# Post-norm attention and FFN layer on 8 cores: two own chunks projected together, and the statistics of the last down set cut into steps

## The diff under test

In the first stage chunk 1 is loaded right behind chunk 0 and the first MiB of Wq, ahead of the rest of Wq. K and V of chunk 0 and of chunk 1 are made first; then, for each of the 16 column tiles of Wq, Q of chunk 0 and Q of chunk 1 follow each other. Chunks 4, 3 and 2 come next, then 5, 6 and 7; the 16 tiles of Q of chunk 2 are split in two halves, behind the K and V of chunk 2 and of chunk 5. The slots and the waits of the loads follow the new order, and the first `prep` loads wait for V of all eight chunks instead of six. The input row 0 for the first layernorm goes to another place in SBUF (once `wkv`) and is loaded at head 8 of the attention loop instead of head 15.

In the last down set the statistics of rows 0, 4, 1, 5 and of rows 2, 6 are no longer made in one piece at the end of a group: their aggregation and seed come after the second product of the next group, and one Newton step after each of the fourth, fifth and sixth. Those of rows 3 and 7 stay in one piece at the end. ScalarE normalises both halves of the first six rows and one half of the last two; VectorE, which had normalised one half of all eight at the end, keeps the other half of the last two. The order of the stores follows.

```diff
--- before.py
+++ after.py
@@ -21,8 +21,10 @@
 EPS = 1e-5
 MAGIC = 1597463007.0
 
-CHUNKS = [0, 4, 1, 5, 2, 6, 7, 3]
-CSLOT = [0, 3, 2, 3, 0, 3, 2, 1]
+CHUNKS = [0, 1, 4, 3, 2, 5, 6, 7]
+CSLOT = [0, 2, 3, 1, 0, 3, 2, 3]
+QSEQ = [(c, f) for f in range(16) for c in (0, 1)] + [(2, f) for f in range(16)]
+QPART = {1: (0, 32), 4: (32, 40), 5: (40, 48)}
 
 NPREP = 32
 NHALF = 2 * NPREP
@@ -36,6 +38,7 @@
 ROW_ORDER = (4, 5, 6, 7, 0, 1, 2, 3)
 TAIL_ROWS = (0, 4, 1, 5, 2, 6, 3, 7)
 TAIL_STAT = (0, 4, 6)
+TAIL_ACT = 6
 
 SEM_NAMES = (
     ["d_wkv%d" % j for j in range(4)] + ["d_wo%d" % j for j in range(4)]
@@ -189,7 +192,7 @@
             if row >= 14:
                 o = 2048 + (row % 2) * 2048
                 return QHYf[:, o + a:o + c]
-            o = 4096 + (row % 2) * 2048
+            o = 8192 if row == 0 else 4096 + (row % 2) * 2048
             return PXf[:, o + a:o + c]
 
         Y1B = PX[:, 20480:22528]
@@ -326,22 +329,21 @@
                 e.dma_start(PX[:, j * 2048:(j + 1) * 2048],
                             xt_h[0:128, j * 2048:(j + 1) * 2048]).then_inc(S["d_xf%d" % j], 16)
             e.dma_start(WB[:, 0:2048], wq_h[0:128, 0:2048]).then_inc(S["d_wq0"], 16)
+            chunk(1, 2)
             e.dma_start(WB[:, 2048:4096], wq_h[0:128, 2048:4096]).then_inc(S["d_wq0b"], 16)
             for j in range(1, 8):
                 e.dma_start(WB[:, j * 4096:(j + 1) * 4096],
                             wq_h[j * 128:(j + 1) * 128, :]).then_inc(S["d_wq%d" % j], 16)
             chunk(4, 3)
-            chunk(1, 2)
             chunk(3, 1)
-            e.wait_ge(S["s_q"], 16)
+            e.wait_ge(S["s_q"], 32)
             chunk(2, 0)
-            e.wait_ge(S["s_v"], 2)
+            e.wait_ge(S["s_v"], 3)
             chunk(5, 3)
-            e.wait_ge(S["s_v"], 4)
-            e.wait_ge(S["s_q"], 32)
-            chunk(6, 3)
-            chunk(7, 2)
+            chunk(6, 2)
             e.wait_ge(S["s_v"], 6)
+            chunk(7, 3)
+            e.wait_ge(S["s_v"], 8)
             prep_load(0)
             prep_load(1)
             for hu in range(NHALF):
@@ -444,11 +446,11 @@
                 dst = QHY[:, b * 8192 + h * 512: b * 8192 + (h + 1) * 512]
                 e.dma_start_transpose(dst.rearrange("p (g t) -> p g t", g=4), ost(idx, 0, 512)
                                       ).then_inc(S["d_oT%d" % (idx % 4)], 16)
+                if idx == 8:
+                    e.dma_start(r1(0, 0, 2048), xn_h[0:128, :]).then_inc(S["d_x0"], 16)
                 if idx == 15:
                     e.wait_ge(S["s_q"], 64)
-                    for row in range(2):
-                        e.dma_start(r1(row, 0, 2048), xn_h[row * 128:(row + 1) * 128, :]
-                                    ).then_inc(S["d_x%d" % row], 16)
+                    e.dma_start(r1(1, 0, 2048), xn_h[128:256, :]).then_inc(S["d_x1"], 16)
                 if idx >= 20 and idx % 4 == 0:
                     row_out((idx - 20) // 4)
             row_out(11)
@@ -512,10 +514,15 @@
             e.wait_ge(S["d_out3"], 32)
             r_load(1, 3)
             for i, tt in enumerate(TAIL_ROWS):
-                e.wait_ge(S["s_yn"], 16 + i + 1)
-                y_store(1, tt, 0)
-                e.wait_ge(S["s_yl"], i + 1)
-                y_store(1, tt, 1)
+                if i < TAIL_ACT:
+                    for dcp in range(2):
+                        e.wait_ge(S["s_yn"], 16 + 2 * i + dcp + 1)
+                        y_store(1, tt, dcp)
+                else:
+                    e.wait_ge(S["s_yl"], i - TAIL_ACT + 1)
+                    y_store(1, tt, 1)
+                    e.wait_ge(S["s_yn"], 16 + TAIL_ACT + i + 1)
+                    y_store(1, tt, 0)
             for tt in range(8):
                 e.wait_ge(S["d_out%d" % tt], 64)
 
@@ -544,19 +551,18 @@
                                       xc(slot, i)[:, j * 128:(j + 1) * 128], wkv(i, 1),
                                       start=(i == 0), stop=(i == KT - 1))
                 mm.then_inc(S["s_v"], 1)
-                if c < 3:
-                    for f in range(16):
-                        gq = c * 16 + f
-                        if c == 0 and f == 1:
-                            e.wait_ge(S["d_wq0b"], 16)
-                        elif c == 0 and f % 2 == 0:
-                            e.wait_ge(S["d_wq%d" % (f // 2)], 16)
-                        if gq >= 4:
-                            e.wait_ge(S["s_qf"], gq - 3)
-                        for i in range(KT):
-                            mm = e.matmul(bank[gq % 4], wq(f, i), xc(slot, i),
-                                          start=(i == 0), stop=(i == KT - 1))
-                        mm.then_inc(S["s_q"], 1)
+                for gq in range(*QPART.get(ci, (0, 0))):
+                    qc, f = QSEQ[gq]
+                    if qc == 0 and f == 1:
+                        e.wait_ge(S["d_wq0b"], 16)
+                    elif qc == 0 and f % 2 == 0:
+                        e.wait_ge(S["d_wq%d" % (f // 2)], 16)
+                    if gq >= 4:
+                        e.wait_ge(S["s_qf"], gq - 3)
+                    for i in range(KT):
+                        mm = e.matmul(bank[gq % 4], wq(f, i), xc((0, 2, 0)[qc], i),
+                                      start=(i == 0), stop=(i == KT - 1))
+                    mm.then_inc(S["s_q"], 1)
 
             e.wait_ge(S["s_kf"], 8)
             e.wait_ge(S["s_vf"], 8)
@@ -850,14 +856,16 @@
                 if i in TAIL_STAT:
                     e.wait_ge(S["s_rst2"], 3 + TAIL_STAT.index(i))
                 normalize(tt, 0)
+                if i < TAIL_ACT:
+                    normalize(tt, 1)
 
         @block.vector
         def _(e):
             e.memset(AP(VB, 128, [[32 * VST, 128], [VST, 32], [1, 1]]), 1.0).then_inc(S["s_ones"], 1)
             nw = [0]
 
-            def newton(var, y, n):
-                ve, ti, t = NVE[:, 0:n], NTI[:, 0:n], NTT[:, 0:n]
+            def newton_seed(var, y, n):
+                ve, ti = NVE[:, 0:n], NTI[:, 0:n]
                 e.tensor_scalar(ve, var, EPS, None, ALU.add).then_inc(S["s_nw"], 1)
                 nw[0] += 1
                 e.wait_ge(S["s_nw"], nw[0])
@@ -868,18 +876,25 @@
...
+
+            def newton_step(y, n):
+                ve, t = NVE[:, 0:n], NTT[:, 0:n]
+                e.wait_ge(S["s_nw"], nw[0])
+                e.tensor_tensor(t, y, y, ALU.mult).then_inc(S["s_nw"], 1)
...
+                e.scalar_tensor_tensor(t, t, -0.5, ve, ALU.mult, ALU.mult
+                                       ).then_inc(S["s_nw"], 1)
...
+                e.scalar_tensor_tensor(y, t, 1.5, y, ALU.add, ALU.mult
+                                       ).then_inc(S["s_nw"], 1)
+                nw[0] += 1
+
+            def newton(var, y, n):
+                newton_seed(var, y, n)
                 for _ in range(3):
...
+                    newton_step(y, n)
                 e.wait_ge(S["s_nw"], nw[0])
 
@@ -923,11 +938,10 @@
                 e.wait_ge(S["s_v"], ci + 1)
                 e.tensor_copy(AP(VB, c * 4 * VST, [[32 * VST, 128], [VST, 4], [1, 128]]),
                               AP(oa1, 0, [[512, 128], [128, 4], [1, 128]])).then_inc(S["s_vf"], 1)
-                if c < 3:
-                    for f in range(16):
-                        gq = c * 16 + f
-                        e.wait_ge(S["s_q"], gq + 1)
-                        e.tensor_copy(qhy(c, f, 0, 512), bank[gq % 4]).then_inc(S["s_qf"], 1)
+                for gq in range(*QPART.get(ci, (0, 0))):
+                    qc, f = QSEQ[gq]
+                    e.wait_ge(S["s_q"], gq + 1)
+                    e.tensor_copy(qhy(qc, f, 0, 512), bank[gq % 4]).then_inc(S["s_qf"], 1)
 
             def ln_row(row):
                 e.wait_ge(S["s_bn"], 4 * (row + 1))
@@ -1111,25 +1125,44 @@
                 e.bn_stats(BN2[:, o:o + 6], rt(n2, tt, half)).then_inc(S["s_bn2"], 1)
                 nb[0] += 1
 
-            def rows_stat(blk, rows, done):
-                rows = list(rows)
+            def stat_ap(t, w, o, rows):
+                c0 = col(rows[0])
+                return AP(t, w * c0 + o, [[8 * w, 128], [w * (col(rows[1]) - c0), len(rows)]])
+
+            def stat_aggr(blk, rows, done):
                 e.wait_ge(S["s_bn2"], nb[0])
                 for tt in rows:
                     c = col(tt)
                     e.bn_aggr(MV2[:, 2 * c:2 * c + 2], BN2[:, tt * 24:(tt + 1) * 24]
                               ).then_inc(S["s_ag2"], 1)
                 e.wait_ge(S["s_ag2"], blk * 8 + done)
-                t0, n = col(rows[0]), len(rows)
-                st = col(rows[1]) - t0
-
-                def v(t, w, o):
-                    return AP(t, w * t0 + o, [[8 * w, 128], [w * st, n]])
-
                 e.wait_ge(S["s_rst2"], nr[0])
-                newton(v(MV2, 2, 1), v(RS2, 1, 0), n)
-                e.scalar_tensor_tensor(v(NM2, 1, 0), v(MV2, 2, 0), -1.0, v(RS2, 1, 0),
-                                       ALU.mult, ALU.mult).then_inc(S["s_rst2"], 1)
+
```

(62 more changed lines are left out.)

## The program it belongs to

```python
x = L0_attn_Q_input                       # (4, 4096, 2048) float32
# attention: 16 query heads of 128, one shared K head and one shared V head, no mask
Q = (x @ Wq).reshape(b, s, 16, 128);  K = x @ Wk;  V = x @ Wv
attn = softmax(einsum('bshd,btd->bhst', Q, K) / sqrt(128))
out  = einsum('bhst,btd->bshd', attn, V).reshape(b, s, 2048) @ Wo
x = layernorm(x + out)
# feed-forward, hidden 8192
gated = silu(x @ w_gate.T) * (x @ w_up.T)
x = layernorm(x + gated @ w_down.T)       # both layernorms without scale and shift, eps 1e-5
```

## The kernel as it stood

| | us |
|---|---|
| time, median of 3 runs | 4141.85 |
| lowest and highest of them | 4057.28, 4145.66 |
| the profiled execution: its time | 3852.33 |
| its span on the slowest core (core 1) | 3850.7 |
| TensorE busy in it | 3749.5 (97%) |
| VectorE busy in it | 2103.0 (55%) |
| ScalarE busy in it | 1297.8 (34%) |
| GpSimd busy in it | 304.6 (8%) |
| mean granted TensorE clock, cores 0 to 7 | 0.992 to 0.994 |
| moved by its DMA queues | 506.41 MB, mean 132 GB/s |

### Profiler output for the unedited kernel

The page is one execution under the profiler, slowest core; times in us unless marked ns, Lnnn a source line. Parts: engine busy times, 40 slices in busy tenths (PEclk is TensorE's granted clock), DMA queues, the critical chain, the costliest instruction groups (busy, mean ns, idle before and its releaser), DMA issues.

```text
span 3850.7 us, 63810 instructions; the slowest of 8 cores (3830.1 to 3850.7 us)
## 1 busy us (share of the span) xinstructions
PE 3749.5 (97%) x23680; PEld 1962.2 (51%) x23680; DVE 2103.0 (55%) x3327; ACT 1297.8 (34%) x1434; POOL 304.6 (8%) x535
## 2 busy tenths in 40 slices
PE   7999999999999999999999999999999999999995
PEld 3456666666666654444444444444444444444442
DVE  1123323333333356776675676687676676676675
ACT  0039989999999941101101101101200100100100
POOL 1001100000000000000000000000000000000000
PEclk9999999999999999999999999999999999999997
DMA  9625574455455349775555555577954555554462
GB/s 159 102 68 158 132 184 144 136 161 153 135 162 154 97 117 200 151 202 88 87 147 93 88 148 93 88 214 158 200 142 97 88 138 103 87 138 101 86 174 88
DMA packets 166587, 506.41 MB, mean 132 GB/s; under 512 B 80144, under 2 KB 80144, under 8 KB 134672
## 3 DMA queue, kind: packets, MB, share of 16 engines
q0 software_dynamic: 78512, 395.35, 46.0%
q1 hardware_dynamic: 87776, 106.98, 9.7%
HBM read 596.64 MB, written 91.23 MB: 179 GB/s over the span
## 4 chain that ended last, share of the span: by engine, by line
PE 90%; DMA 4%; DVE 3%; issue 1%; SPq 1%; ACT 0%; POOL 0%; DVEq 0%; another core or an unknown queue 0%; POOLq 0%; ACTq 0%
PE stB L690 14%; PE oa L690 13%; PE stA L690 11%; PE oa L573 9%; PE stA L623 6%; PE stB L623 6%; PE stA L701 4%; PE stB L701 4%; PE wop L610 4%; PE oa L701 4%; PE oy L583 3%; PE stB L557 2%; PE oy L701 2%; PE wop L701 2%; PE stA L557 2%; PE wop L594 1%
## 5 line engine op out<-in xcount | busy, mean ns | idle before, releaser
L573 PEld LDWEIGHTS oa<-VB,PX 128*128 128x128 bf16 x6144 | 433.1, 98 | 242.6 <-issue 2.0
L813 ACT ACTIVATE PX<-stA 128x1024 bf16<-128x1024 f32 x512 | 524.2, 1024 | 51.1 <-PE stA L623 21.1
L813 ACT ACTIVATE PX<-stB 128x1024 bf16<-128x1024 f32 x512 | 524.0, 1023 | 49.9 <-PE stB L623 22.2
L828 ACT ACTIVATE PX<-stA 128x512 f32<-128x512 f32 x64 | 38.2, 597 | 1455.2 <-PE stA L690 1455.2
L573 PE MATMUL oa<-VB,PX 128*128 128x129 bf16 x6144 | 516.2, 220 | 0.2 <-ACT PX L813 0.2
L623 PE MATMUL stA<-QHY,KB 128*128 128x512 bf16 x1024 | 305.4, 380 | 3.3 <-ACT PX L813 2.1
L623 PE MATMUL stB<-QHY,KB 128*128 128x512 bf16 x1024 | 305.0, 379 | 0.1
L610 PE MATMUL wop<-WB,QHY 128*128 128x512 bf16 x768 | 282.4, 380 | 6.7 <-DVE PX L954 5.1
L583 PE MATMUL oy<-VB,PX 128*128 128x129 bf16 x2048 | 262.6, 220 | 0.0
L358 POOL DMA_DIRECT2D PX<-wgu_h x256 | 135.5, 530 | 1537.4 <-DVE PX L910 582.0
L690 PE MATMUL stB<-PR,PX 128*128 128x512 bf16 x1024 | 241.9, 379 | 4.0 <-DVE PX L1037 4.0
(11 more groups left out here) (245 smaller groups left out, 5080.0 us busy)
## 6 DMA issues: line engine op xcount, KB each, us to landing
PX<-wgu_h POOLq DMA_DIRECT2D x256, 512.0 KB, 5.7
PX<-wsd_hbm POOLq DMA_DIRECT2D x76, 1024.0 KB, 5.8
PR<-wp_h POOLq DMA_DIRECT2D x64, 1024.0 KB, 7.9
wsd_hbm<-PR POOLq DMA_DIRECT2D x64, 640.0 KB, 5.0
PX<-wpd_h POOLq DMA_DIRECT2D x32, 1024.0 KB, 9.3
PX<-xn_h SPq DMA_DIRECT2D x14, 1024.0 KB, 9.6
y1f_hbm<-PX SPq DMA_DIRECT2D x14, 1024.0 KB, 5.3
QHY<-y1f_hbm SPq DMA_DIRECT2D x24, 512.0 KB, 16.1
```

The source lines that it names most:

```text
L573: mm = e.matmul(oa2[idx % 2][:, g * 130: g * 130 + 129], ex(gp, sub * 512 + g * 128, sub * 512 + (g + 1) * 128), vn_ap(t), start=(t == 0 a ...
L813: e.activation(ex(gp, 0, 1024), st2[p % 2][:, :], AF.Exp, scale=SCALE).then_inc(S["s_exp"], 1)
```

## On the chip

Change in run time: -0.68%.

The changed kernel took 3912.4 us (median of 8 runs, 3825.7 to 4543.8). Over 8 runs the kernel before took 4008.0 us (3851.2 to 4200.8). The ratio of after to before is 0.9932, with a 95% interval of 0.9917 to 0.9946: 0.5 to 0.8% faster. The medians of all runs lie further apart than this ratio, because in some runs of either kernel the cores of one die were granted a lower clock (in the run of 4543.8 us four cores had 0.82 and needed 4511 to 4542 us, while the other four needed 3812 to 3822), and the ratio leaves those runs out.

A forecast was written before the change was run, and what follows sets the result against it. TensorE was taken to set the end almost everywhere; start +4, row 0 -5, steps -9 and stores -16 gave -26 us, from 4141.9 to 4116 us, range 4018 to 4143.

The forecast's parts named there:

- The first stage: Start of the kernel: TensorE idles some 8 us for chunk 1, the old 4.2 us wait goes, net 4 us lost.
- The reading of the queue: Start: the full queue supplies a MiB in 3.1 us, so chunk 1 ends the first 11 MiB at about 42 us.
- Using each weight tile for two chunks: Start, Q of both chunks: using a tile for both saves no matmul and no weight load.
- The early row 0: Attention, first output row: the 5.1 us wait for VectorE comes from input row 0's late load; earlier loading returns 5 us.
- The steps: End: TensorE's waits for Newton chains and slow matmuls cost some 12 us; steps leave some 3, so 9 gained.
- The stores: End: fifteen of sixteen stores waited for VectorE's normalising; with four half rows left, about 10 us instead of 26.7, gaining 16.
- The sum: Whole kernel: +4 - 5 - 9 - 16 = -26 us, 0.6%, from 4141.9 to 4116 us.

The follow-up runs named there:

- run 23680: Not the label of a run: "run" is a verb here, both kernels run 23680 matmuls with as many weight loads.

## Looking back

### Why the size of the gain was right and the predicted time was not

**The cause.** The change made the kernel 0.68% faster (ratio 0.9932, 0.9917 to 0.9946), some 26 us, and the largest part lies at the very end. In the kernel before, 15 of the 16 stores of the last eight row blocks were issued after VectorE's first normalised half row, at the very end; now 12 are out before the last statistics. From the last statistics to the end, 23.9 us became 9.5 (medians of the eight cores). With that part alone (ScalarE normalises both halves of six rows, and their stores go out as they come) the kernel took 0.9961 of the time, with an interval from 0.9941 to 0.9980, and those 23.9 us became 7.8. With nothing but another order of issue for the same stores they became 16.5. The steps of the statistics gained another 9 us and the early row 0 some 4, and the new first stage cost 6.

**The first stage: the sign was right, the loss was reckoned too small.** I had said that TensorE would wait 8 us for chunk 1 early, save 4.2 later, and lose 4 net. The median over the cores is 6.4 lost, and 7.8 with the new first stage alone. The reading of the queue held: the second half of chunk 1 was reckoned to land at 42 us, and its matmuls started at 42.91. The waits for it were 2.81 and 4.93 us, 7.7 together. Three things were missing. Chunk 2, now loaded only after the 32 tiles of Q of the first two chunks, is waited for too (2.13 us). With the wait of 4.93 us the clock falls: between 42 and 48 us the granted clock is 0.50, that is 1.2 GHz instead of 2.4, and the 64 short matmuls of V of chunk 1 take 4.83 us where others take 3.74. The Trainium skill, page "TensorE: Matmul & The Clock Gate", Part 1, says that the array gets half its clock when it has been idle. The rows agree for the wait of 4.93 us; at those of 2.81 and 2.13 us the clock stayed at 1.00. The kernel before had such a fall as well, at its wait of 3.97 us at 101 us (clock 0.66 between 100 and 105 us), so the fall costs only the 1.1 us of V more than before. And V of chunk 0 takes 5.52 us instead of 4.28: from 28 to 31 us its matmuls go at 12 to 13 a microsecond, the pace of V of chunk 1 at a clock of 0.50, though the row of the clock says 1.00 there. Why is open. Using each weight tile for two chunks saved nothing on TensorE: both kernels run 23680 matmuls with as many weight loads.

**The early row 0: the wait was the late load's.** I had put TensorE's wait of 5.1 us on VectorE down to input row 0 landing late, and given it back whole. The load took 30 to 34 us in the kernel before; with the early load alone the waits before the output projection are 0.0 on all cores, against 2.8 to 6.7. The stretch became 6.4 us shorter in the whole change, of which 4.2 are this wait (median 4.4 before, 0.2 after); the other 2.2 aren't explained.

**The steps: right in sum.** VectorE's statistics, made in one piece, had held TensorE; in steps between the products they hold it less. I had counted 12 us of waits and slow matmuls, less 3 for new waits, 9 gained. With the steps alone, TensorE's idle time in the last set went from 8.1 to 1.2 us and its length from 60.9 to 50.7; the last statistics follow 1.2 us later behind the last matmul, which I hadn't counted, while the new waits were 1.2 us and not 3. Net 9.0 us; 8.9 in the whole change. The kernel took 0.9977 of the time with the steps alone, with an interval from 0.9965 to 0.9989. The Trainium skill, page "Perfetto Trace Analysis", section "Optimizing Scalar/DVE Operations", says that if VectorE isn't saturated but causes bubbles on other engines, breaking up instructions may let work be completed sooner. Here it was a chain of small instructions that was broken up, and not one instruction; the trace agrees for it, with VectorE only 55% busy over the span.

**The stores: right in kind, close in size.** Fifteen stores had waited behind VectorE's first half row, and only four now come behind the last statistics. I had reckoned 10 us from the last statistics to the end and a gain of 16, from the slowest core (26.7 us). The medians went from 23.9 to 9.5, a gain of 14.4; on the slowest cores from 26.7 to 9.8, which is 16.9.

**The sum and the time.** I had forecast -26 us, 0.6%. The profiled spans differ by 26.6 us and the medians of the stretches add up to -25.5. That the sum is so near is partly luck: the first stage cost 2.4 us more than counted and the stores gained 1.6 less, and this was made good by 1.4 us in the stretch of row 0 and by 2.2 us in two stretches to which I had given nothing. The step that failed is the one that turned this into a time: I took it off the median of the first three runs of the kernel before, 4141.9 us, and drew the range, 4018 to 4143, around those runs' spread. (Their spread less the gain is 4031 to 4120; the rest of the range was a margin without a source.) The level of single runs moves by several per cent with the clock that a die is granted, far more than the change. Over 8 runs the same kernel has a median of 4008.0, and 3851.2 as its lowest; the changed one has 3912.4, outside the range. Of the 229.5 us between 4141.9 and 3912.4 the change explains 26. The profile had shown the kernel at 3852 us with a clock of 0.99, 205 us below the lowest of those three runs. That was evidence that the low level occurs, and the range should have reached down to 3852 less 26, which is 3826, near the changed kernel's lowest run (3825.7).

**What stays open.** Whether the 6 us lost in the first stage are lost at the end of the kernel too. The whole change without its new first stage took 0.9968 of the kernel before, with an interval from 0.9919 to 1.0016, which can't be told from 0.9932; with the new first stage alone the median span was 3844.0 against 3843.8 in one execution each, while attention started 7.8 us later.

### What to carry to other kernels

Count what still has to be stored after the last result is known: a store queue that waits in order behind the one engine that is late turns finished rows into a tail, and another order of issue adds no work. Small dependent chains on VectorE can be cut between the reads of PSUM that TensorE waits for; here 8.1 us of waits became 1.2 with the same work. Before moving a load forward, add up the bytes ahead of it in a full queue, and allow for a lowered clock behind a wait that results.

### What the runs showed of the hardware

A wait of TensorE can cost more than its idle time. After 3.76 us of idle eight matmuls took 3.52 us, after 3.97 us 3.50, and after 4.93 us 3.57; after 0.32, 2.13 and 2.81 us of idle they took 1.89. In the run with the new first stage alone they took 2.57 after 2.02 us, with the clock lowered behind the wait.

The loads of input rows 0 and 1 took 29.6 and 33.9 us when issued 4 us behind a bulk load of the weights of the output projection, where the median of the fourteen loads of this kind is 9.6 us. In the changed kernel the load of row 0, issued at 426.8 us, took 14.1 us, and that of row 1, issued at 551.1 us, still 28.4; nothing waits for it there.

Stores of half a row block that are issued back to back at the end follow each other at 1.3 us in the run with only their order changed, where a single one takes SyncE 0.33 us. In the kernel before the last two are 1.3 us apart on cores 2, 3, 6 and 7, and 0.5 on core 1.
